# Filler matmuls of a causal attention kernel dealt out as whole units, with an output unit at each end of a group of heads

## The edit

Fillers become objects (`Unit`), and a chooser (`Fillers`) takes the next one when it is wanted. A unit that has at most 3 steps more than the quota left (8 at a group's first key tile) is finished, and behind a finished unit no other is begun unless at least 8 of the quota remain. Four output units are kept back for the groups' ends. There, the exponential of the current step is issued in two halves with the reciprocals between them, the normalization is issued, and then at least 12 filler steps follow, new units being output units. The extra pull in the middle of long steps goes away. The second half of an output unit waits for each group of the previous chunk's heads apart. The loads of x are issued at once, and the estimate `pe` of a step that isn't in pairs is 1.0 instead of 1.5 beside its matmuls.

```diff
--- before.py
+++ after.py
@@ -436,9 +436,9 @@
                 by_columns(0, 512, xnT_of(t, kc), w[:, (kc % 4) * 512:(kc % 4) * 512 + 512],
                            start=(kc == 0), stop=False)
                 yield 1.0
-            vS.wait(TE, o_in[c])
             d_wo.wait(TE, 64)
             for gs in range(8):
+                vS.wait(TE, o_in[c, gs // 2])
                 o = gs * 512 + (t % CH) * 128
                 ins = by_columns(0, 512, oT[c % 2][:, o:o + 128],
                                  wo[:, gs * 1024 + half * 512:gs * 1024 + half * 512 + 512],
@@ -522,7 +522,7 @@
 
             return c % NCH >= 2 and shape(c, kt) < 256
 
-        def scores(i, c, g, kt, m0, heads):
+        def scores(c, g, kt, m0, heads):
 
 
             b, w = c // NCH, c % NCH
@@ -538,12 +538,15 @@
                                 fq[c % 2][32 * m:32 * m + 6, g * 512 + off:(g + 1) * 512],
                                 start=True, stop=True, tile_position=(32 * m, 0))
             q_used[c % 2] = tS.inc(ins)
-            tS.wait(SE, tS.n)
+
+        def exps(i, c, kt, mm, m0, heads):
+            off = shape(c, kt)
+            tS.wait(SE, mm)
             tS.wait(SE, ex_free[i % 3])
             dims = [[512, heads], [1, 512 - off]]
             n = sS.inc(SE.activation(view(ex[i % 3], m0 * 512 + off, dims), view(S, m0 * 512 + off, dims),
                                      AF.Exp, scale=SCALE))
-            for p in pairs:
+            for p in range(m0 // 2, (m0 + heads) // 2):
                 s_free[p] = n
 
         def mask(i, c, g, kt, tok):
@@ -591,9 +594,7 @@
             for part, acc in enumerate((OA, OB)):
                 o = (2 * g + part) * 512
                 vS.inc(VE.tensor_tensor(oT[c % 2][:, o:o + 512], acc[:], rden[:], OP.mult))
-            acc_free[0] = vS.n
-            if g == 3:
-                o_in[c] = vS.n
+            acc_free[0] = o_in[c, g] = vS.n
 
 
         ext = deque()
@@ -631,10 +632,7 @@
                 def piece():
                     ln_apply(t, rstd[t], on_pe)
                     if t + 3 < NT:
-                        if on_pe:
-                            load_x(t + 3)
-                        else:
-                            later.append(lambda: load_x(t + 3))
+                        load_x(t + 3)
                     return True
                 return piece
 
@@ -663,47 +661,75 @@
             lns.popleft()()
 
 
-        def chunk_units(c):
-            nxt, prev = c + 1, c - 1
-            qk = [qk_unit(nxt, p) for p in range(2)] if nxt < NC else []
-            vs = deque(v_unit(nxt * CH + t, h) for t in range(CH) for h in range(2)) if nxt < NC else deque()
-            outs = deque(out_unit(prev * CH + t, h) for t in range(CH) for h in range(2)) if c else deque()
-            cost = 8.0 * len(qk) + 8.0 * len(vs) + 16.0 * len(outs) + (32.0 if c == 0 else 0.0)
-            units = deque()
-            if c == 0:
-                units.extend([qk[0], *[vs.popleft() for _ in range(4)], qk[1], *vs, bias_unit()])
-            elif not qk:
-                units.extend(outs)
-            else:
-                units.extend([qk[0], vs.popleft(), vs.popleft()])
-                while outs:
-                    units.append(outs.popleft())
-                    if vs:
-                        units.append(vs.popleft())
-                    if len(outs) == 6:
-                        units.append(qk[1])
-            return units, cost
-
-        pend = deque()
-        ends = deque()
-        i = 0
-
-        def pull(units, state, target):
-
-            while units and state[0] < target:
-                try:
-                    state[0] += next(units[0])
-                except StopIteration:
-                    units.popleft()
-                    return
-
-        def finish_sums(p):
-
-            sums(*p)
-            _, c, g, kt, _ = p
-            if kt == 4 * (c % NCH) + 3:
-                mm = tS.n
-                ends.append((c, g, mm, reciprocals()))
+        class Unit:
+
+
+            def __init__(self, gen, cost):
+                self.gen, self.left = gen, cost
+
+            def run(self, n):
+                while n > 0 and self.left > 0:
+                    done = next(self.gen)
+                    self.left -= done
+                    n -= done
+                if self.left <= 0:
+                    for _ in self.gen:
+                        raise AssertionError("cost")
+
+        class Fillers:
+
+
+
+            def __init__(self, c):
+                nxt, prev = c + 1, c - 1
+                self.qk, self.vs, self.outs = deque(), deque(), deque()
+                if nxt < NC:
+                    self.qk.extend(Unit(qk_unit(nxt, p), 8.0) for p in range(2))
+                    self.vs.extend(Unit(v_unit(nxt * CH + t, h), 8.0) for t in range(CH) for h in range(2))
+                if c == 0:
+                    self.vs.append(Unit(bias_unit(), 32.0))
+                else:
+                    self.outs.extend(Unit(out_unit(prev * CH + t, h), 16.0)
+                                     for t in range(CH) for h in range(2))
+                self.now = None
+                self.done = 0.0
+                self.started = 0
+                self.ends = 4
+                self.cost = sum(u.left for q in (self.qk, self.vs, self.outs) for u in q)
+
+            def choose(self, end):
+                n = self.started
+                self.started += 1
+                if self.qk and not end and n != 1 and (n == 0 or n >= 5):
+                    return self.qk.popleft()
+                spare = len(self.outs) - self.ends
+                if self.outs and (end or not self.vs or 16 * spare > 8 * len(self.vs)):
+                    return self.outs.popleft()
+                for q in (self.vs, self.qk, self.outs):
+                    if q:
+                        return q.popleft()
+                return None
+
+            def work(self, target, end=False, slack=3.0):
+                while self.done < target - 0.4:
+                    if self.now is None:
+                        self.now = self.choose(end)
+                        if self.now is None:
+                            return
+                    u = self.now
+                    n = target - self.done
+                    n = u.left if u.left <= n + slack else n
+                    left = u.left
+                    u.run(n)
+                    self.done += left - u.left
+                    if u.left > 0:
+                        return
+                    self.now = None
+                    if target - self.done < 8.0 and not end:
+                        return
+
+            def rest(self):
+                self.work(1e9, True)
 
         def quotas(c, steps, cost):
 
@@ -712,7 +738,7 @@
                 return (512 - shape(c, kt)) / 512
             act = [of(kt) * 1.72 + (0.34 if in_pairs(c, kt) else 0.87) + (1.2 if kt == 1 else 0.0)
                    for _, kt in steps]
-            pe = [5 * of(kt) + 2.0 if in_pairs(c, kt) else 4 * of(kt) + 1.5 for _, kt in steps]
+            pe = [5 * of(kt) + 2.0 if in_pairs(c, kt) else 4 * of(kt) + 1.0 for _, kt in steps]
             least = [12.0 if kt == 1 else 0.0 for _, kt in steps]
             low, high = 0.0, 100.0
             for _ in range(60):
@@ -721,39 +747,51 @@
                 low, high = (r, high) if sum(q) < cost else (low, r)
             return q
 
+        def last_of_group(p):
+            return p[3] == 4 * (p[1] % NCH) + 3
+
+        pend = deque()
+        i = 0
         for c in range(NC):
             w = c % NCH
-            units, cost = chunk_units(c)
+            fill = Fillers(c)
             pieces_at_once[0] = 2 if c == 0 else 1
             if c + 2 < NC:
                 lns.extend(ln_pipeline(range((c + 2) * CH, (c + 3) * CH)))
             steps = [(g, kt) for g in range(4) for kt in range(4 * w + 4)]
-            quota = quotas(c, steps, cost)
-            state, target = [0.0], 0.0
+            quota = quotas(c, steps, fill.cost)
+            target = 0.0
             for k, (g, kt) in enumerate(steps):
                 pairs = in_pairs(c, kt)
-                scores(i, c, g, kt, 0, 2 if pairs else 4)
-                if quota[k] > 9.0 and k >= 2:
-                    pull(units, state, target + 0.45 * quota[k])
-                if len(pend) == 2:
-                    finish_sums(pend.popleft())
+                due = pend.popleft() if len(pend) == 2 else None
+                end = due is not None and last_of_group(due)
+                scores(c, g, kt, 0, 2 if pairs else 4)
+                mm = tS.n
+                exps(i, c, kt, mm, 0, 2 if pairs or end else 4)
+                if due is not None:
+                    sums(*due)
+                if end:
+                    ended, r = tS.n, reciprocals()
                 if pairs:
-                    scores(i, c, g, kt, 2, 2)
+                    scores(c, g, kt, 2, 2)
+                    mm = tS.n
+                if pairs or end:
```

(24 more changed lines are left out.)

## The program it belongs to

```python
xn = layernorm(x)                                  # x: 32 x 2048 x 1024, float32
# attention: 16 heads, head size 64
q1, q2, k1, k2 = (xn @ W.T).reshape(B, T, 16, 4)   # for each of W1_q, W2_q, W1_k, W2_k
L_q = exterior(q1, q2)       # 6 products p1_i*p2_j - p1_j*p2_i, divided by their norm
L_k = exterior(k1, k2) @ J6.T                      # a signed permutation of the 6
scores = einsum('bqhc,bkhc->bhqk', L_q, L_k) * 6 ** -0.5
attn = softmax(where(causal, scores, -inf))
v = (xn @ W_v.T + b_v).reshape(B, T, 16, 64)
att = einsum('bhqk,bkhd->bqhd', attn, v).reshape(B, T, 1024) @ W_out.T + b_out
# feed-forward: W_real, W_imag (512 x 512) are unfolded from two small factors each
re, im = split(xn, 2)
ffn = concat([re @ W_real.T - im @ W_imag.T + b_r, re @ W_imag.T + im @ W_real.T + b_i])
return x + att + ffn
```

## The kernel as it stood

| | |
|---|---|
| executions timed | 1905.94, 2067.63, 2083.47 us (median 2067.63) |
| the profiled execution | 1913.69 us, span of its slowest core 1912.6 us |
| spans of the cores | 1883.5 to 1912.6 us |
| TensorE matmul busy | 1613.9 us, 84% of the span |
| ScalarE busy | 1200.9 us, 63% |
| VectorE busy | 693.3 us, 36% |
| granted TensorE clock, mean of the slowest core | 0.954 |
| the chain that ended last | TensorE 65%, ScalarE 14%, VectorE 10%, issue 7% |

### Its profile

How to read it: one execution, slowest core, us unless ns; L and a number is a source line. 1 busy time by engine, 2 the same in 40 slices (tenths; PEclk the granted TensorE clock), 3 DMA queues, 4 the chain that set the end, 5 groups by cost and what they waited for, 6 DMA issues and landing times.

```text
span 1912.6 us, 57310 instructions; the slowest of 8 cores (1883.5 to 1912.6 us)
## 1 busy us (share of the span) xinstructions
PE 1613.9 (84%) x24704; PEld 632.8 (33%) x24704; DVE 693.3 (36%) x1323; ACT 1200.9 (63%) x1361; POOL 246.5 (13%) x199
## 2 busy tenths in 40 slices
PE   1456788899988888999988888999988889989997
PEld 0222333333334433333334433333334333332223
DVE  2555533322335543332335543332235543221011
ACT  1133567778863567778863566768873556768770
POOL 4830111010011111010011110110010111100001
PEclk9888999999999999999999999999999999998769
DMA  9023142122134442222224432232124431210002
GB/s 185 16 68 100 52 117 62 51 79 51 55 75 129 101 106 62 63 78 51 51 79 109 108 102 63 64 93 51 51 79 100 113 75 46 61 46 23 23 23 89
DMA packets 158487, 141.19 MB, mean 74 GB/s; under 512 B 128160, under 2 KB 132384, under 8 KB 158240
## 3 DMA queue, kind: packets, MB, share of 16 engines
q1 hardware_dynamic: 153856, 132.75, 26.4%
q0 software_dynamic: 4384, 4.78, 1.7%
HBM read 78.32 MB, written 33.55 MB: 58 GB/s over the span
## 4 chain that ended last, share of the span: by engine, by line
PE 65%; ACT 14%; DVE 10%; issue 7%; SPq 2%; DMA 1%; DVEq 0%; ACTq 0%
PE F L280 35%; PE S L536 13%; ACT ex L544 11%; PE OA L572 7%; PE DN L572 5%; PE OB L572 5%; DVE oT L593 3%; DVE xb L453 1%; DVE vt L413 1%; ACT rden L585 1%; ACT rden L583 1%; DMA xst<-x 1%; DVE qks L299 1%; SPq L185 1%; DVE xnb L223 1%
## 5 line engine op out<-in xcount | busy, mean ns | idle before, releaser
L544 ACT ACTIVATE ex<-S 128x1024 bf16<-128x1024 f32 (+3 forms) x1024 | 1075.5, 1077 | 513.5 <-PE S L536 502.3
L536 PE MATMUL S<-fq,fk 6*128 6x512 bf16 (+3 forms) x2560 | 385.7, 362 | 61.4 <-ACT ex L544 49.7
L426 POOL TENSOR_TENSOR xb<-xb,outb 128x512 f32<-128x512 f32 x128 | 166.8, 1324 | 1621.9 <-DMA xb<-x 1545.7
L280 PE MATMUL F<-wv,xnT 128*32 128x512 bf16 x4096 | 270.9, 400 | 40.6 <-DVE qks L300 16.4
L572 PE MATMUL OA<-ex,vt 128*32 128x512 bf16 (+3 forms) x2560 | 242.9, 369 | 71.3 <-DVE oT L593 65.7
L280 PE MATMUL F<-wo,oT 128*32 128x512 bf16 x4096 | 280.1, 385 | 3.0 <-DVE oT L593 3.0
L536 PEld LDWEIGHTS S<-fq,fk 6*128 6x128 bf16 x2560 | 102.0, 91 | 471.0 <-issue 466.9
L572 PE MATMUL OB<-ex,vt 128*32 128x512 bf16 (+3 forms) x2560 | 239.3, 362 | 0.0
L572 PE MATMUL DN<-ex,ones 128*32 128x512 bf16 (+3 forms) x2560 | 238.6, 361 | 0.0
L453 DVE TENSOR_TENSOR xb<-F,xb 128x512 f32<-128x512 f32 x128 | 88.4, 690 | 378.7 <-PE F L280 229.5
L554 DVE TENSOR_TENSOR ex<-ex,tri 128x512 bf16<-128x512 bf16 x256 | 108.2, 433 | 307.8 <-ACT ex L544 307.2
(11 more groups left out here) (61 smaller groups left out, 847.8 us busy)
## 6 DMA issues: line engine op xcount, KB each, us to landing
xst<-x SPq DMA_DIRECT2D x64, 512.0 KB, 4.4
xb<-x SPq DMA_DIRECT2D x64, 512.0 KB, 3.6
y<-xb SPq DMA_DIRECT2D x64, 512.0 KB, 2.9
wv<-wvT POOLq DMA_DIRECT2D x4, 512.0 KB, 22.1
wo<-woP POOLq DMA_DIRECT2D x4, 512.0 KB, 32.9
fq<-fpad SPq DMA_TRANSPOSE x60, 2.5
fk<-fpad SPq DMA_TRANSPOSE x60, 2.5
xnT<-xnb SPq DMA_TRANSPOSE x56, 3.5
```

The lines of the kernel that those rows point to most:

```text
L280: ins = TE.matmul(F[32 * j:32 * j + 32, lo:hi], stationary[:, 32 * j:32 * j + 32], moving, start=start, stop=stop, tile_position=(0, 32 * j))
L426: gS.inc(GE.tensor_tensor(xb[s][:, h * 512:(h + 1) * 512], xb[s][:, h * 512:(h + 1) * 512], outb[:, h * 512:(h + 1) * 512], OP.add))
L536: ins = TE.matmul(S[:, m * 512 + off:(m + 1) * 512], fk[32 * m:32 * m + 6, o:o + 128], fq[c % 2][32 * m:32 * m + 6, g * 512 + off:(g + 1) ...
L544: n = sS.inc(SE.activation(view(ex[i % 3], m0 * 512 + off, dims), view(S, m0 * 512 + off, dims), AF.Exp, scale=SCALE))
```

## Forecast, written ahead of the run

TensorE, 84% busy, was taken to bound the attention chunks, with ScalarE the next limit. From 1,905.94 us, gains of 50 and 40 less a price of 40 gave 50 us less: 1,858 us, range 1,815 to 1,910.

## Timing with the edit

Faster: a run takes 4.8% less time than it did.

| | before | after |
|---|---|---|
| executions timed, us | 1905.94, 1918.63, 2067.63, 2083.47 | 1814.60, 1821.92, 1827.44, 1996.68 |
| median of all, us | 1993.13 | 1824.68 |
| span of the slowest core in the profiled execution, us | 1912.6 | 1813.5 |
| spans of the cores, us | 1883.5 to 1912.6 | 1792.4 to 1813.5 |
| TensorE busy, us | 1613.9 | 1581.0 |

The ratio of the times after to before is 0.9524, 95% interval 0.9415 to 0.9634: 4.8% faster. The ratio leaves out 1996.68, 2067.63 and 2083.47 us, executions in which a die ran at a lower clock throughout.

What follows compares the result with a forecast made beforehand.

Steps and rivals of the forecast that it cites:

- The wait at the groups' ends: TensorE's wait for the normalization at group ends, 65.7 us: 12 filler steps behind it were to remove 50 us.
- The waits for F: TensorE's waits for the filler tile's eviction, 76.6 us: finishing units that nearly fit was to save 40 us.
- runs behind scores and sums: Away from group ends, a finished unit's eviction was to run behind scores and sums, 1.40 us between two filler rows.
- ScalarE's supply: After 12 filler steps at once, steps without filler lose 0.75 us each at 32 ends: 50 us at most, 40 taken.
- The two terms of 40 us: 40 us gained from waits for F's eviction, and 40 us lost in filler-free steps at ScalarE's pace.
- The way to the other side: Fillers bunch, ScalarE's price doubles, evictions wait behind the normalization and save nothing: near 1,935 us; slower by over 2%, 0.08.

## Afterwards

### Why the prediction was near, and where its sum was off

The prediction was 1,858 us (1,815 to 1,910), from 1,905.94 us before less 50 us: 50 us of the wait at the groups' ends and 40 us of the waits for F gained, 40 us lost to ScalarE; the kernel took 1,815 to 1,827 us, and the ratio was 0.952.

**The main cause.** TensorE used to stand still at the end of each group of heads while ScalarE made the reciprocals and VectorE multiplied the group's sums by them: 65.7 us, now 10.6 us. That is 55 of the 68 us by which TensorE's waits fell. Fillers are matmuls of the projections that TensorE makes between the steps of the attention, four of them to a filler step. The step in which a group ends had 12 filler steps in the old kernel too, but 5 of them stood ahead of the group's last sums and 7 behind (medians at the 48 ends outside the chunks with 4 key tiles). The change puts all 12 behind, 2.6 us by the trace (three times 0.86 us), beside a chain that took 3.1 us from the last sum of one group to the first of the next. With 8 behind, when the ends were treated like any other step, the wait is 37.5 us and the ratio 0.972.

But these steps pay only because they seldom have to wait for an eviction. Each unit leaves its result in the one PSUM tile F, which VectorE must evict before the next unit may begin, and behind the normalization this eviction waits for the whole chain. At the 48 ends TensorE waited 7 us for F behind the last sums, before 20.5 us. With 12 steps behind the last sums in the old order of units (and the 5 ahead of them kept) the wait for the normalization was 0.2 us and the kernel 6.4% slower: its waits for F were 191 us, 121 of them at those places. Without finishing nearly finished units early the new kernel was 2.3% slower than the old one (149 us, 91.5 of them there), and without a fresh unit of 16 steps at the end only 1.2% faster (88 us, 31 of them there).

**The wait at the groups' ends, 50 of 65.7 us.** Right: 55 us went. The reason given, 12 filler steps placed behind the normalization, is the right one; what was not seen is that 12 stood in the same step before, in part on the wrong side of the sums.

**The waits for F, 40 of 76.6 us.** Mis-sized: 13 us went. The reason was seen and its weight was not: cut at each chunk's first scores, about 40 us of these waits lie in the four chunks with 4 key tiles, where a step takes 13 filler steps and several units, and about 40 us are left there. The other chunks save 12 to 13. Nearly all of that (13.5 us) is saved between the last sums of a group and the next first ones, and not where an eviction "runs behind scores and sums". What the rules for units do is keep most waits for evictions out of this stretch. Their worth shows only when one is taken away (85 us more of waits for F without the early finish, 24 without the fresh output unit).

**ScalarE's supply, 40 us of price.** Wrong: the wait for the exponential was 49.7 and is 48.7 us. The price was worked out for 12 filler steps at once, 8 to 9 more than a step's share, as if they were new. But the step of a group's end held 12 before as well (12.2 and 11.8 in the mean with 12 and 16 key tiles outside the last chunk, 12.0 and 12.0 after), so most of the bunching was there already. What is new is the early finish in the step ahead of it, from 3.5 to 7.8 filler steps with 16 key tiles, and the step behind it falls from 3.5 to 0.5. Cut by chunk as above, the wait fell in the chunks with 12 key tiles, from 3.3 to 2.0 us each, with 16 it rose from about 4.1 to 4.9, and only in the last chunk did it rise much, from 5 to 11 us. The working has a slip too: 0.75 us three times at each of 32 ends is 72 us, not 50 at most.

**Left out: the clock.** The sum had no term for it. The slowest core spent some 176 us at the lower clock before and 98 after, and its busy time fell by 33 us, a third of the gain. But 28 of these 33 us lie in the last chunk (granted clock 0.81 in it before, 0.97 to 0.98 after), where the longest wait before was 1.7 us, over 30 us ahead of the fall to the lower level, and where cores of one run differ: 75 us at the lower clock on the slowest core before, none on two others. Taking the medians of the eight cores, busy time fell by 18 us of 93. What sets the clock in the last chunk is not shown, and this part of the gain may be chance.

In the other runs a low clock goes with long waits: those with waits of 149 to 198 us for F have the lowest mean clocks, 0.906 to 0.935. In one of them a wait of 3.40 us is followed by 16 matmuls in 1.90 us at a granted clock of 0.50. The Trainium skill, TensorE: Matmul & The Clock Gate, section HAM oscillation, says that a matmul loop whose waits for data are long drops to the lower clock again and again; the traces here agree, with a wait for an eviction in the place of a DMA. The section Loop structure matters more than you think says of a loop whose next matmuls follow at once that a copy out of PSUM on VectorE doesn't break TensorE's warmth. Here the next matmuls could not follow at once: in the run without the early finish such a copy, queued behind the normalization, was what TensorE waited 3.40 us for.

**How near it was, and why.** The two terms of 40 us were both far too large and cancelled each other; that the time came out within 2% owes much to this, and that is luck. With the measured sizes the waits give 55 + 13 = 68 us instead of 50. The 33 us of busy time, which the sum lacked, make it 101 us; from the profiled 1913.69 us that is 1,813 us, and 1814.60 us were measured, at the fast edge of the range.

**The way to the other side, 1,935 us.** It was to come from units that end inside the stretch and evict behind the normalization, from a doubled price of ScalarE and from evictions that save nothing. The first part was named rightly: with the early finish taken away it happened, at 1,946 to 1,955 us. The price of ScalarE had no part in it: the wait for the exponential was 41.6 us there. The change avoids this way by its two rules.

**Not separated.** Of the 4.8 points the end rule carries 2.0. Issuing finished units' evictions at once is worth 1.0 in the old kernel, and the halved exponential not more than 1 (0.955 beside 0.950, intervals overlapping). The remaining part, some 2 points, was not taken apart further: no filler ahead of the last sums, the normalization ahead of all the step's fillers, the order of units, the output unit's wait for each group apart, the loads of x issued at once and the other estimate `pe` in the quotas.

### What to carry to other kernels

When an in-order engine has a slow dependent chain to cover, look at the engines in the chain as queues too: whatever the covering work needs from them (here the eviction of its only PSUM tile) stands behind the chain. Look first at where the covering work stands: ahead of the last input of the chain it covers nothing. Cover with work that asks for nothing until the chain is done: start a long unit just behind a finished one, and finish short remainders beforehand. Watch that a removed wait doesn't come back under another name; the line to check is the sum of all waits of the engine, and with it the granted clock.

### What the runs showed of the hardware

A wait of about 3 us costs more than itself. At an end of the kernel without the early finish, TensorE waited 3.40 us and then ran at a granted clock of 0.50 from 906 to 910 us. Over the whole kernel, 12 steps behind the sums in the old order of units raised the waits for F by 114 us and the time by about 130 us although they saved 64 us at the groups' ends; the mean granted clock of the slowest core fell from 0.961 to 0.920 with it, and its busy time rose by 69 us for the same matmuls. A low clock can also come without a long wait: in the last chunk of the kernel before, TensorE was busy for 94% of a stretch of 100 us at a mean clock of 0.81 on one core, while two other cores spent none of that chunk at the lower clock. The transposing DMAs made no difference to the time: with plain DMAs of the same bytes in their place the kernel took 0.997 (0.994 to 1.000) of it.
